# Graph attention on one core: a new order of TensorE's work in each slot, and stores one step later

### What is the reference?

```python
h = x
for l in range(2):
    hh = h @ W[l]                       # (6250, 128)
    rh = edge_attr @ Wr[l]              # (106250, 128)
    hs = hh[src]
    e = hs @ a[:d] + (hh @ a[d:2*d])[dst] + rh @ a[2*d:]
    e = where(e > 0, e, 0.01 * e)
    alpha = segment_softmax(e, dst)     # over the edges of one destination
    agg = segment_sum(alpha[:, None] * (hs + rh), dst)
    h = relu(agg + hh @ Loop[l])
return layernorm(x + h)
```

### What was edited?

In every slot that has a following group, TensorE now finishes the 13 adjacency products and the carried one first, then lays the following group's rows, does the middle piece of dense work ("rows"), and lays the columns. Stores of results, and in the second layer the loads of the rows for the residual, are issued one step later. In the setup the products of weights come ahead of those for the dense groups, and VectorE's steps are arranged to match, with two steps fewer.

```diff
# sync engine
-                    if not (isinstance(i, int) and i < RING):
-                        store(l, i - RING, slot, n - RING)
-                    if l == L - 1:
-                        sp.dma_start(residual[:, slot, :], x[bass.ds(at, P), :]).then_inc(residual_loaded[slot], 16)
+                    if not (isinstance(i, int) and i <= RING):
+                        store(l, i - RING - 1, (slot - 1) % RING, n - RING - 1)
+                    if l == L - 1 and not (isinstance(i, int) and i == 0):
+                        load_own_rows(i - 1, (slot - 1) % RING)
...
                 def finish_layer(l, more):
+                    store(l, GS - RING - 1, RING - 1, (l + 1) * GS - RING)
+                    if l == L - 1:
+                        load_own_rows(GS - 1, RING - 1)
# TensorE, in each slot
-                            fill("rows")
-
-                            rows_last = first and step < LATE_ROWS or last and step == SLOTS - 2
-                            between = has_after and not rows_last
-                            if between:
-                                carry_peaks()
-                                if step == CHAIN_AT and scoring(kind):
-                                    lay_dense_rows(of_ours)
-                                add_edges(slot, n, range(ROWS_AT, COLUMNS_AT))
-                                back_to_columns(after, n + 1)
-                                window_scores()
                             if step == PARTS_AT and building(kind):
                                 turn_parts(of_built)
                             if step == MEANS_AT and building(kind):
                                 turn_dense_means(of_built)
-                            ins = add_edges(slot, n, range(COLUMNS_AT if between else ROWS_AT, K), not has_before)
+                            ins = add_edges(slot, n, range(ROWS_AT, K), not has_before)
                             if has_before:
                                 ins = add_carried(slot, n)
                             ins.then_inc(summed_up, 1)
-                            if has_after and rows_last:
+                            if has_after:
                                 carry_peaks()
+                            if step == CHAIN_AT and scoring(kind):
+                                lay_dense_rows(of_ours)
+                            fill("rows")
+                            if has_after:
                                 back_to_columns(after, n + 1)
                                 window_scores()
# ScalarE: take_cells(of_built, builds.get("rows", ())) moves from ahead of the carried weight
# to ahead of exps of the next group
# setup, VectorE: the weights' factors and copies right after the masks, penalties by subtraction
-            step(V.tensor_tensor(head_pen[:], dst_f[:], dst_f[:, :, 0:1].broadcast_to([P, G, K]), ALU.not_equal))
-            step(V.tensor_scalar(head_pen[:], head_pen[:], -BIG, None, ALU.mult))
+            step(V.tensor_scalar(unsorted[:], dst_f[:], BIG, None, ALU.mult))
+            step(V.tensor_tensor(head_pen[:], unsorted[:, :, 0:1].broadcast_to([P, G, K]), unsorted[:],
+                                 ALU.subtract))
# setup, TensorE: products of weights first, then those that need the dense groups' tiles,
# then the product that gathers the faults
```

More of the change, by code:

```diff
@@ L55 @@
 PLAIN = 2 * RING
-LATE_ROWS = RING
 def split(groups):
@@ L523, in gnn_program @@
         EARLY = 3
-        WINDOW_TURN_AT, TURN_AT, FEATURES_AT, ROWS_AT, COLUMNS_AT = 3, 6, 8, 8, 10
+        WINDOW_TURN_AT, TURN_AT, FEATURES_AT, ROWS_AT = 3, 6, 8, 8
         def step_on(slot, turn, k):
@@ L584, in gnn_program @@
         DVE_MASKS = 36
[L585 to L589, removed]
+        DVE_TURNS = 39
+        DVE_ROWS = 56
+        DVE_TILES = 64
+        DVE_FAULTS = 79
+        DVE_ALL = 84
         SELECTORS = [(identity, 0, -1, 1.0), (shift_down, 1, -1, 1.0), (shift_up, -1, -1, 1.0),
@@ L751, in load_window, with load_own_rows @@
                                  node_table(l)[bass.ds(at, P), :]).then_inc(window_loaded[slot], 16)
-                    if not (isinstance(i, int) and i < RING):
-                        store(l, i - RING, slot, n - RING)
-                    if l == L - 1:
-                        sp.dma_start(residual[:, slot, :], x[bass.ds(at, P), :]).then_inc(residual_loaded[slot], 16)
+                    if not (isinstance(i, int) and i <= RING):
+                        store(l, i - RING - 1, (slot - 1) % RING, n - RING - 1)
+                    if l == L - 1 and not (isinstance(i, int) and i == 0):
+                        load_own_rows(i - 1, (slot - 1) % RING)
+                def load_own_rows(i, slot):
+                    at = base_of(GD + i)
+                    sp.dma_start(residual[:, slot, :], x[bass.ds(at, P), :]).then_inc(residual_loaded[slot], 16)
                 def store_features(quarter):
@@ L984, in _ @@
             assert made[0] == DVE_MASKS
-            step(V.tensor_tensor(step_pen[:, :, 1:K], dst_f[:, :, 1:K], dst_f[:, :, 0:K - 1], ALU.not_equal))
-            step(V.tensor_scalar(step_pen[:], step_pen[:], -BIG, None, ALU.mult))
-            step(V.tensor_copy(back_pen[:], step_pen[:, :, K:0:-1]))
-            step(V.tensor_tensor(head_pen[:], dst_f[:], dst_f[:, :, 0:1].broadcast_to([P, G, K]), ALU.not_equal))
-            step(V.tensor_scalar(head_pen[:], head_pen[:], -BIG, None, ALU.mult))
-            step(V.tensor_tensor(tail_pen[:], dst_f[:], dst_f[:, :, K - 1:K].broadcast_to([P, G, K]),
-                                 ALU.not_equal))
-            step(V.tensor_scalar(tail_pen[:], tail_pen[:], -BIG, None, ALU.mult))
+            dve.wait_ge(weights_loaded, NW)
+            for l in range(L):
+                for c in range(3):
+                    ins = V.tensor_scalar(att_wide[:, l, c, :], ones[:], att_sb[:, 3 * l + c:3 * l + c + 1],
+                                          None, ALU.mult)
+            step(ins)
+            dve.wait_ge(pe_made, 2)
+            step(V.tensor_copy(w_turned[:], spare[2][:, 0:L * D].rearrange("p (l d) -> p l d", l=L)))
+            step(V.tensor_copy(wr_turned[:], spare[2][:, L * D:2 * L * D].rearrange("p (l d) -> p l d", l=L)))
+            assert made[0] == DVE_TURNS
+            step(V.tensor_scalar(unsorted[:], dst_f[:], BIG, None, ALU.mult))
+            step(V.tensor_tensor(step_pen[:, :, 1:K], unsorted[:, :, 0:K - 1], unsorted[:, :, 1:K], ALU.subtract))
+            step(V.tensor_copy(back_pen[:], step_pen[:, :, K:0:-1]))
+            step(V.tensor_tensor(head_pen[:], unsorted[:, :, 0:1].broadcast_to([P, G, K]), unsorted[:],
+                                 ALU.subtract))
+            step(V.tensor_tensor(tail_pen[:], unsorted[:], unsorted[:, :, K - 1:K].broadcast_to([P, G, K]),
+                                 ALU.subtract))
             step(V.tensor_scalar(carry_pen[:, 1:G], base_step[:, 1:G], partition[:, 0:1], -BIG,
@@ L1019, in _ @@
             assert made[0] == DVE_TILES, made[0]
-            dve.wait_ge(pe_made, 2)
-            step(V.tensor_tensor(step_c[:], dst_c[:], spare[1][:, 0:GD * K].rearrange("p (g k) -> p g k", k=K),
-                                 ALU.subtract))
-            step(V.tensor_scalar(wide_c[:], step_c[:], float(SPAN - 1), None, ALU.is_gt))
-            step(V.tensor_reduce(faults[:, 4:5], wide_c[:], AX.XY, ALU.max))
-            step(V.scalar_tensor_tensor(key_c[:], key_c[:], float(SPAN), step_c[:], ALU.mult, ALU.add))
[L1026 to L1031, removed]
-            step(V.tensor_tensor(shared[:], shared[:], from_first[:, 0:1], ALU.mult))
-            step(V.tensor_tensor(shift_at[:], partition[:], base[:, GD:GD + 1], ALU.add))
-            step(V.tensor_tensor(shift_at[:], shift_at[:], base[:, GD - 1:GD], ALU.subtract))
-            step(V.tensor_scalar(to_last[:], column[0:1, :], float(P - 1), None, ALU.is_equal))
-            step(V.tensor_tensor(reach[:], base[:, GD + 1:GD + 2], base[:, GD - 1:GD], ALU.subtract))
-            step(V.tensor_scalar(faults[:, 5:6], reach[:], float(P), None, ALU.is_lt))
[L1039 to L1045, removed]
             dve.wait_ge(pe_made, 3)
[L1047 to L1050, removed]
             for l in range(L):
@@ L1057, in _ @@
             step(ins)
-            step(V.tensor_reduce(fault_row[:], ps_chain[0:1, P:P + 6], AX.X, ALU.max))
-            step(V.tensor_scalar(fault_row[:], fault_row[:], 1.0, None, ALU.min))
+            dve.wait_ge(pe_made, 4)
+            step(V.tensor_tensor(step_c[:], dst_c[:], ps_turns[:, 0:GD * K].rearrange("p (g k) -> p g k", k=K),
+                                 ALU.subtract))
+            step(V.tensor_scalar(wide_c[:], step_c[:], float(SPAN - 1), None, ALU.is_gt))
+            step(V.tensor_reduce(faults[:, 4:5], wide_c[:], AX.XY, ALU.max))
+            step(V.scalar_tensor_tensor(key_c[:], key_c[:], float(SPAN), step_c[:], ALU.mult, ALU.add))
+            for h in range(2):
```

(36 more changed lines are left out.)

### What did one profiled run look like?

One profiled execution on the slowest core, in us unless ns is written; L12 is line 12 of the kernel. 1 busy time (PEld: TensorE's weight loads), 2 busy tenths in 40 slices (PEclk: granted clock), 3 DMA queues, 4 the chain that ended last, 5 costly groups with the idle time before them and its releaser, 6 DMA issues. The chain is left out here.

```text
span 2071.1 us, 37426 instructions
## 1 busy us (share of the span) xinstructions
PE 1730.7 (84%) x8563; PEld 1339.4 (65%) x8563; DVE 1481.4 (72%) x7931; ACT 858.7 (41%) x2861; POOL 1515.2 (73%) x1582
## 2 busy tenths in 40 slices
PE   1778889989888988899848788999888889988997
PEld 1556667757676766677636566777667666766675
DVE  6887668866776776676535676787778777877865
ACT  0232445344434543454323334453444354435633
POOL 7567677777777777777647777777777777777773
PEclk8687889988988998899968877999899989989998
DMA  7385455545544554544455544554555355544541
GB/s 198 91 150 130 113 137 126 128 113 129 126 109 114 132 127 107 126 117 111 102 142 130 130 113 116 133 134 109 128 133 140 97 132 138 133 115 127 125 115 38
DMA packets 352095, 254.24 MB, mean 123 GB/s; under 512 B 51839, under 2 KB 325753, under 8 KB 351865
## 3 DMA queue, kind: packets, MB, share of 16 engines
q1 hardware_dynamic: 301945, 148.64, 27.3%
q0 software_dynamic: 49920, 103.08, 22.2%
HBM read 239.78 MB, written 11.80 MB: 121 GB/s over the span
## 5 line engine op out<-in xcount | busy, mean ns | idle before, releaser
L1674 PE MATMUL ps_sum<-planes 128*128 128x260 f32 x3120 | 928.3, 438 | 23.0 <-ACT planes L2007 18.3
L617 POOL DMA_INDIRECT planes<-hidden,src_idx x780 | 750.8, 963 | 265.5 <-issue 236.5
L617 POOL DMA_INDIRECT planes<-features,src_idx x676 | 657.1, 972 | 212.3 <-issue 211.1
L1674 PEld LDWEIGHTS ps_sum<-planes 128*128 128x128 f32 x3120 | 627.2, 216 | 153.4 <-issue 37.0
L1111 DVE CUSTOM_DVE_ANT_0 product<-planes,ps_vec 128x256 f32<-128x256 f32 x1560 | 550.7, 417 | 14.7 <-PE ps_vec L1623 7.2
L2007 ACT ACTIVATE planes<-planes,alpha 128x128 f32<-128x128 f32 x1560 | 505.0, 393 | 3.9
L1071 DVE TENSOR_SCALAR planes<-column,rel 128x128 f32<-128x128 f32 x1560 | 322.3, 297 | 3.1 <-issue 1.7
L2014 ACT ACTIVATE alpha<-lowered 128x13 f32<-128x13 f32 x120 | 25.6, 213 | 483.5 <-DVE lowered L1161 483.4
L1650 PE MATMUL ps_chain<-shift_down,run_fwd 128*1 128x128 f32 x240 | 51.2, 299 | 204.4 <-DVE run_bwd L1136 204.4
L1650 PEld LDWEIGHTS ps_chain<-shift_down,run_fwd 128*1 128x1 f32 x240 | 10.3, 81 | 219.4 <-DVE run_bwd L1136 217.9
L617 POOL DMA_INDIRECT planes<-x,src_idx x104 | 102.7, 988 | 49.9 <-issue 49.6
(11 more groups left out here) (307 smaller groups left out, 2379.8 us busy)
## 6 DMA issues: line engine op xcount, KB each, us to landing
planes<-edge_attr SPq DMA_DIRECT2D x120, 832.0 KB
planes<-hidden,src_idx POOLq DMA_INDIRECT x780
planes<-features,src_idx POOLq DMA_INDIRECT x676
src_row<-row_table SPq DMA_DIRECT2D x8, 832.0 KB
hot_edges<-edge_attr SPq DMA_DIRECT2D x8, 832.0 KB, 8.4
hidden<-result SPq DMA_DIRECT2D x60, 64.5 KB
window<-x SPq DMA_DIRECT2D x60, 64.0 KB
window<-hidden SPq DMA_DIRECT2D x60, 64.0 KB
```

The lines of the kernel that those rows point to most:

```text
L617: nc.gpsimd.indirect_dma_start(planes[:, X_OF[slot], t, 0:width], None, what[0:N, :], bass.IndirectOffsetOnAxis(ap=src_idx[:, slot, t:t + ...
L1674: ins = T.matmul(ps_sum[b][:, 0:S_COLS], planes[:, HOT_OF[slot], t, 0:D], added_of(slot, t), start=t == 0, stop=alone and t == K - 1)
```

### What were the times without the change?

| what | us |
|---|---|
| median of 3 runs (lowest, highest) | 2072.81 (2068.76, 2080.15) |
| profiled execution, its own time | 2072.93 |
| span of the profile | 2071.1 |
| TensorE matmul busy | 1730.7 (84%) |
| VectorE busy | 1481.4 (72%) |
| GpSimd busy | 1515.2 (73%) |
| ScalarE busy | 858.7 (41%) |
| mean granted clock of TensorE | 0.87 |

### Did it help?

Change in run time: -1.7%.

The changed kernel takes 2036.36 us (2034.11 to 2041.35), against 2073.54 us before; the ratio is 0.9828 with an interval of 0.9804 to 0.9853.

A forecast was written before the change was run, and what follows sets the result against it. GpSimd's row gathers were taken to bound the kernel. From 2073 us, 16 us came off for the fourteenth group's earlier gathers (at 246.7) and 2 for the tails, giving 2055 us, range 2041 to 2071.

The forecast's parts named there:

- GpSimd sets the pace: GpSimd, whole kernel: 13 row gathers for each of 120 groups, about 16.6 us a group, fill about 2000 of 2071 us.
- The store ahead of the indices: Sync queue, sixth group: waiting to store group one's result delays the next indices; storing later restarts GpSimd near 91, 16 us sooner.
- The lead must be carried by the sums: First layer's ring slots: the lead holds only if sums finish sooner, 1.4 us a group, 7 us over groups six to ten.
- The setup: Start of the kernel: the shorter setup gives perhaps 3 us towards the gather at 246.7 coming about 16 us earlier.
- The tails: Work after the last gathers: may give 1 us each, 2 us in the sum.
- Every gather costs the same before and after: GpSimd's gathers: each with its gap priced at about 0.97 + 0.31 = 1.28 us, with no term for a change.
- the second layer stays as it is: Second layer: GpSimd never waits there, so no gain or loss, as TensorE's bubble is met by shorter waits for the runs.
- The feared slow side: Dense groups, TensorE near 90% busy: an uncovered bubble makes it slower than the gathers, 2081 us; slower by over 0.5%: 0.13.
- a bubble of 1.6 us a group: TensorE, between rows and weights: the new order adds some 1.6 us idle a group.
- its waits for the runs shrink by 3 us a group: TensorE: waits for the runs shrink by the 3 us of products now done before them, offsetting the bubble.

### Why the pauses were forecast and half of the gain was not

The forecast was 2055 us, 18 us less than before, with 2041 as the lower end of its range; measured were 2036.36 us, 37 us less.

**Main cause.** GpSimd's gathers set the pace of the kernel, and the change removes time in which GpSimd stood still early in the first layer. In place of three pauses of 16.7, 2.3 and 6.6 us (25.6 us) there is one of 5.2 us. As the usual gap of 0.3 us stays where a pause goes, that is 19.7 of the 38.8 us between the profiles. It takes two parts of the change at once. With the stores one step later alone the kernel took 2073.17 us (ratio 1.0001): the three pauses became seven shorter ones of 26.9 us, as the ring of four slots was full and the sums that empty it ended when they had before. With the new order on TensorE alone it took 2055.89 us (0.9918), the long pause still there. With both and the old setup it took 2045.55 us (0.9875), and with the new setup too 2036.36 us (0.9828). With everything but the late stores it took 2050.10 us (0.9882).

**"GpSimd sets the pace": right.** 13 gathers a group at 0.96 us and the 0.3 us gap behind each still fill 2004 of 2032 us. The Trainium skill says in "Perfetto Trace Analysis" (section "DMA Instruction — SWDGE (GPSIMD)") that the profiler's end of such a DMA is the end of writing descriptors, not of moving data. This trace agrees: the last gather of the second layer's first group ends at 1039.1 us in the trace, and VectorE, which stood waiting for its data, went on at 1043.6.

**The store ahead of the indices: right.** The sync queue waited 24.1 us for the first result, and the indices of the sixth group stood behind that wait. The forecast put the restart near 91 us; with the late stores alone it was 91.3, in the changed kernel 88.9. With the stores put back in the changed kernel the pause was 15.0 us and the time 2050.10 us. The wait is not the whole of the pause. The indices went out 10.6 us after the second sum was complete (99.7 for 89.1), and then took 7.6 us until the gathers began, where they took 2.4 us with the late stores alone. The late stores also move the store of a quarter of the feature table away from just ahead of them, and no run parts the two.

**The lead must be carried by the sums: right, but sized too low.** A slot of the ring comes free when its sum is complete. The forecast was 1.4 us a group over groups six to ten, 9 us more by an earlier fifth sum and a shorter setup, and the fourteenth group 16 us sooner. It came 22.1 us sooner. From the end of the fifth sum to that of the tenth the kernel before took 238.6 - 148.9 = 89.7 us and the changed one 212.7 - 134.5 = 78.2 us, 2.3 us a group. The gathers of five groups take about 82 us (65 times 0.96 + 0.30), so before the change the sums in this stretch were slower than the gathers, and after it they are faster. The fifth sum ended 14.4 us sooner, not 9: the new order alone brings it 9.0 us sooner where 6 were forecast, and the new setup alone 7.6 where 3 were.

Between these ends VectorE was busy 66.5 us before and 66.4 us after, and its waits on TensorE fell from 21.4 to 9.8 us. (For each group it needs three things from TensorE: the "rows" and then the "columns" in which the next group's peaks are laid, and the group's totals, which come with the finished sum.) The wait for columns fell from 10.7 to 3.7 us, to 0.7 us a group where 1 was forecast. The wait for totals went from 4.8 us to nothing, as forecast, and the wait for rows rose only from 5.3 to 6.1 us. The forecast's own figures already give more than the 1.4 us that it used: 12.4 us of column waits over six groups, less 1 us a group, and 4.8 us for totals come to 1.9 us a group.

The clock does not explain it. In the four kernels with the old order the five sums took 89.3 to 89.8 us, at granted clocks of 0.76 to 0.80 of 2.4 GHz from 142 to 250 us. In the four with the new order they took 78.1 to 78.6 us, at 0.82 to 0.86. Within each four the clock moved by 0.04 and the time of the sums by at most 0.5 us.

**The setup: mis-sized.** 3 us were allowed. The second sum ended 6.3 us sooner (82.8 for 89.1) with a setup in which the products of weights no longer stand behind vector work on the dense groups (those done without gathers); its other edits, penalties by subtraction and two vector steps fewer, were not tried apart. Alone the setup is worth 0.0015 of the time, with an interval that reaches 1. On top of the other two parts it is worth 0.0047 (10 us), with intervals that just overlap (0.9804 to 0.9853 and 0.9840 to 0.9911). Between those two profiles, 11.7 us apart, the pauses give 6.1 us, shorter gathers 5.0 and the tails 0.7.

**The tails: mis-sized.** 2 us were allowed for the work behind the last gather of both layers. Before, it was 28.0 and 27.4 us, after 24.6 and 23.3: 7.6 us. This belongs to the order on TensorE. In the four kernels with the old order the two tails add up to 55.4 to 57.3 us, in the four with the new one to 47.9 to 51.5.

**Every gather costs the same before and after: the step that failed.** The forecast priced a gather with its gap at 1.28 us in both kernels and put nothing for a change in it. The gathers took 1510.6 us before and 1499.2 us after, 11.4 us less. Of this, 9.0 us lie in the first layer (759.8 to 750.8) and 2.4 us in the second (750.8 to 748.4). So the forecast's "the second layer stays as it is" held nearly: from its first gather to that of its last group it took 972.3 and 969.7 us.

The difference follows the edits. The gathers of both layers together took, in us, in one profile of each of eight kernels:

| | old order | new order |
|---|---|---|
| old setup (stores as before; stores late) | 1510.6; 1510.5 | 1502.5; 1504.2 |
| new setup (stores as before; stores late) | 1505.2; 1503.2 | 1497.4; 1499.2 |

The new order takes 4 to 8 us off and the new setup 5 to 7 us, and the late stores change at most 2 us.

What in these edits does it stays open. The median gather is 0.944 us in both; a minority is longer. Before, 115 of the 319 gathers during which VectorE wrote the one-hot planes took more than 0.98 us, and 76 of the 1241 others; after, 108 of 333 and 54 of 1227. The Trainium skill, "DMA: Bandwidth & Descriptors", section "SWDGE vs HWDGE vs iDMA", says that GpSimd writes its descriptors into rings in SBUF, and that VectorE locks it out of them in its two-port modes. The larger share of long gathers beside those writes fits that. It does not account for the fall, of which the larger part, 6.9 of the 11.4 us, lies with the gathers beside which no plane was written. No run took the vector writes away.

The terms of the profiles: pauses 19.7, tails 7.6, shorter gathers 11.4, in all 38.7 against 38.8 measured. Forecast were 16, 2 and 0. The gathers are the largest of the three misses.

**The feared slow side did not come.** It was forecast that TensorE gets a bubble of 1.6 us a group, idle time between laying the next group's rows and adding up its weighed rows, and that its waits for the runs shrink by 3 us a group. Both were far smaller. Its waits ahead of the columns, for VectorE's carried peaks, rose from 14.4 to 50.1 us, and those ahead of the products of the sum, most of them for weighed rows, from 23.0 to 62.7 us. The wait ahead of the rows, for the runs, fell from 204.4 to 126.5 us. These two rises come to 75.4 us and the fall to 77.9 us, each about 0.6 us a group: an even trade. VectorE, which had stood 84.1 us ahead of the operation that needs gathered data, then stood 191.9 us ahead of it. The engines behind the gathers have more slack than before, and so the gathers, not TensorE, remain the limit. (The forecast's price of this side was a slip: 0.4 us over half of the 120 groups is 24 us, which makes 2079 us and not 2081.)

**What is left of the pauses.** The one of 5.2 us ahead of the fourteenth group comes from the same queue: after the loads at 198.4 us it waits for `alpha_d` (the weights of a dense group), stores it at 218.6, and fetches the next indices at 222.0, while the tenth sum, which frees the slot, ended at 212.7. That this store costs those 5 us was not tried.

### What carries over to other kernels?

Look at the engine that is never idle for long, list its few long pauses, and ask of each which instruction stood ahead of the load it waited for in the issuing queue. A store that waits for a fresh result must not stand ahead of loads whose slot is already free. But the time of a pause that is removed comes back later if the ring is full behind it: check, from the ends of the work that frees the slots, that this work comes sooner too, and judge such changes together, since one part alone can measure as nothing.

### What was not expected of the hardware?

- The time of GpSimd's row gathers is not fixed: 0.94 us at the least, 0.972 us on average before and 0.962 after over the 676 gathers of the first layer that read the feature table, with single ones up to 3.0 us. In 1560 gathers this spread is worth up to 39 us, and it fell by 11 us when only the work of other engines and the place of the stores were changed.
- A pause that was removed came back in pieces while the ring limited: with the stores one step later and nothing else changed, 25.6 us of GpSimd's pauses in three pieces became 26.9 us in seven, and the time stayed within 0.2%.
- An index load that went out right behind a store of a quarter of the feature table took long to be usable: issued at 99.7 us, it let the gathers start only at 107.3. With the stores one step later alone the same load was issued at 89.0 us with no such store just ahead, and the gathers began at 91.3. In the four kernels with the stores at their old step this took 7.6 to 8.5 us. That the table's store is the cause was not tried by itself.
